# A recommender tower on one core: TensorE work cut into narrow column tiles

**Profile.** One profiled execution on the slowest core, in us unless ns is written; L12 is line 12 of the kernel. 1 busy time (PEld: TensorE's weight loads), 2 busy tenths in 40 slices (PEclk: granted clock), 3 DMA queues, 4 the chain that ended last, 5 costly groups with the idle time before them and its releaser, 6 DMA issues.

```text
span 178.9 us, 9422 instructions
## 1 busy us (share of the span) xinstructions
PE 166.7 (93%) x3983; PEld 121.7 (68%) x3983; DVE 130.4 (73%) x352; ACT 114.4 (64%) x423; POOL 102.4 (57%) x108
## 2 busy tenths in 40 slices
PE   6999989999999999999899999999899999998853
PEld 3385554679687867786778696686667767876632
DVE  4758759765688967787978897879856878889321
ACT  3120726555489877868897797777957697877330
POOL 2777777777777777777777777777775000000000
PEclk9999999999999999999999999999999999999995
DMA  4754745621111111111111111111111000000000
GB/s 106 177 141 163 198 93 156 165 47 33 28 33 26 32 27 29 33 28 31 32 23 32 27 34 32 27 28 33 30 28 29 4 4 5 4 4 5 7 0 2
DMA packets 8257, 8.65 MB, mean 48 GB/s; under 512 B 4158, under 2 KB 4984, under 8 KB 8216
## 3 DMA queue, kind: packets, MB, share of 16 engines
q0 software_dynamic: 3328, 3.41, 10.4%
q1 hardware_dynamic: 4743, 4.59, 8.9%
q10 hardware_dynamic: 144, 0.05, 0.1%
HBM read 8.05 MB, written 0.01 MB: 45 GB/s over the span
## 4 chain that ended last, share of the span: by engine, by line
PE 82%; DVE 8%; ACT 6%; issue 3%; ACTq 0%; DVEq 0%
PE pL L589 10%; PE pM L503 10%; PE pA L515 9%; PE pT L488 9%; PE pZ L531 7%; PE pW L608 6%; PE pT L479 4%; PE pW L621 4%; PE pZ L544 4%; PE pM L419 4%; PE pM L425 2%; PE pW L572 2%; PE pL L572 2%; DVE crossed L1524 2%; PE pW L614 2%
## 5 line engine op out<-in xcount | busy, mean ns | idle before, releaser
L366 POOL DMA_INDIRECT emb<-in_tables,rows_sb x104 | 102.2, 982 | 34.4 <-issue 31.4
L971 ACT ACTIVATE embs<-emb,rstd 128x64 f32<-128x64 f32 x104 | 27.7, 340 | 1.8 <-DVE rstd L1477 1.8
L1487 DVE SCALAR_TENSOR_TENSOR y<-pA,gs_sb,shift 128x1024 f32<-128x1024 f32 (+1 forms) x17 | 21.0, 1232 | 3.4 <-PE pA L515 3.3
L952 ACT ACTIVATE embT<-pT 128x256 f32<-128x256 f32 (+1 forms) x32 | 11.0, 344 | 15.6 <-PE pT L479 15.5
L1513 DVE TENSOR_TENSOR tx<-y,rstd 128x512 f32<-128x512 f32 (+1 forms) x34 | 20.8, 654 | 0.1
L488 PE MATMUL pT<-gram,embT 128*128 128x128 f32 x104 | 19.8, 304 | 1.2 <-ACT embT L952 0.8
L1497 DVE TENSOR_REDUCE ss<-sq 128x32 f32<-128x1024 f32 (+1 forms) x17 | 19.5, 1146 | 0.8 <-ACT sq L987 0.5
L1461 DVE TENSOR_TENSOR prod<-pT,emb 128x256 f32<-128x256 f32 (+1 forms) x32 | 12.1, 378 | 10.1 <-PE pT L488 9.9
L515 PE MATMUL pA<-m_sb,ws_sb 64*128 64x512 f32 (+1 forms) x68 | 18.3, 616 | 0.0
L503 PE MATMUL pM<-mix_sb,embs 64*128 64x96 f32 (+3 forms) x260 | 18.1, 278 | 0.0
L987 ACT ACTIVATE sq<-y 128x1024 f32<-128x1024 f32 (+1 forms) x17 | 17.1, 1004 | 0.9 <-DVE y L1487 0.8
(11 more groups left out here) (106 smaller groups left out, 265.4 us busy)
## 6 DMA issues: line engine op xcount, KB each, us to landing
emb<-in_tables,rows_sb POOLq DMA_INDIRECT x104, 2.6
w_sb<-in_w SPq DMA_DIRECT2D x5, 256.0 KB, 3.2
wl_sb<-in_wl SPq DMA_DIRECT2D x4, 256.0 KB, 4.2
dense_sb<-in_dense SPq DMA_DIRECT2D x1, 512.0 KB, 3.8
w_sb<-in_w SPq DMA_DIRECT2D x1, 512.0 KB
fold_sb<-in_fold SPq DMA_DIRECT2D x1, 256.0 KB
wsi_sb<-in_wsi SPq DMA_DIRECT2D x1, 208.0 KB, 2.4
wd_sb<-in_wd SPq DMA_DIRECT2D x1, 128.0 KB, 4.0
```

The lines of the kernel that those rows point to most:

```text
L366: pool.indirect_dma_start(emb[:, q, pair, D_SPARSE * half:D_SPARSE * (half + 1)], None, tables[:, :], bass.IndirectOffsetOnAxis(rows_sb[:, ...
L971: a = act.activation(embs[:, q % 2, k, cols], emb[:, q, k, cols], ACT.Copy, scale=rstd1[:, r % 2, at:at + 1])
L1487: dve.scalar_tensor_tensor(y2[:, n % 2, 0:2 * u.size].rearrange("e (h b) c -> e h (b c)", h=2), pA[:, :].rearrange("e (h w) -> e h w", h=2 ...
```

**Starting point.**

- median of 3 runs: 180.95 us (180.66 to 182.56)
- the profiled execution's own time: 181.73 us
- its span in the trace: 178.9 us
- TensorE (PE) busy: 166.7 us, 93%, 3983 instructions
- weight loads (PEld) busy: 121.7 us, 68%
- VectorE (DVE) busy: 130.4 us, 73%
- ScalarE (ACT) busy: 114.4 us, 64%
- GpSimd (POOL) busy: 102.4 us, 57%
- mean granted TensorE clock: 0.986
- chain that ended last: PE 82%, DVE 8%, ACT 6%, issue 3%

**Computes.**

```python
e = jnp.stack([tbl_0[ids[:, 0]], ..., tbl_25[ids[:, 25]]], axis=1)      # 512 x 26 x 64
x = layer_norm(dense_t @ Wd.T, gd, bd)                                   # 512 x 128
y = layer_norm(jnp.einsum('bnd,ed->bne', e, Ws), gs, bs)                 # 512 x 26 x 128
y = jnp.einsum('bne,pn->bep', y, Wsi)                                    # 26 -> 32
y = jnp.swapaxes(layer_norm(y, gsi, bsi), 1, 2)
T = jnp.concatenate([x[:, None, :], y], axis=1)                          # 512 x 33 x 128
Z = jnp.einsum('bnd,bmd->bnm', T, T)
z = layer_norm(Z[:, TRIL_I, TRIL_J] @ Wl.T, gl, bl) * mask               # first 384 of 512 kept
h = jnp.concatenate([z, dense_t], axis=1)
h = jnp.maximum(h @ W_top1 + b_top1, 0.0)
h = jnp.maximum(h @ W_top2 + b_top2, 0.0)
return h @ W_top3
```

**Modification.** The turns, the Gram products, the sums and the turns of the last layers write 32 output partitions by one matmul, four to a tile, where one wrote 128; the turns become matmuls by the identity. Mix and projection, two row halves of 64 before, become eight tiles of 64 rows by 32 columns. The calls of TensorE, ScalarE and VectorE come in a new order.

```diff
+COLUMN_GROUPS = [slice(P // 4 * c, P // 4 * (c + 1)) for c in range(4)]
...
# stage_t
-                    mm = pe.transpose(pT[:, P * (k - lo):P * (k - lo + 1)], emb[:, UNITS[n].q, k, :], eye_sb[:, :])
+                    for cols in COLUMN_GROUPS:
+                        mm = pe.matmul(pT[cols, P * (k - lo):P * (k - lo + 1)], emb[:, UNITS[n].q, k, cols], eye_sb[:, :], start=True, stop=True)
...
# stage_u
-                    mm = pe.matmul(pT[:, 2 * P + P * k:2 * P + P * (k + 1)], embT[:, r % 2, P * k:P * (k + 1)],
-                                   gram[:, :], start=True, stop=True)
+                    for c, cols in enumerate(COLUMN_GROUPS):
+                        rows = slice(P * k + P // 4 * c, P * k + P // 4 * (c + 1))
+                        mm = pe.matmul(pT[cols, 2 * P + P * k:2 * P + P * (k + 1)], embT[:, r % 2, rows], gram[:, :],
+                                       start=True, stop=True)
...
# stage_m
-                        mm = pe.matmul(
-                            pM[:, at:at + PROJ * count], embs[rows, u.q % 2, t, :],
-                            mix_sb[rows, col:col + count, :].rearrange("p b c -> p (b c)"),
-                            start=t == segments[0][0], stop=t == segments[-1][0], skip_group_check=True)
+                        for cols in COLUMN_GROUPS:
+                            mm = pe.matmul(
+                                pM[cols, at:at + PROJ * count], embs[rows, u.q % 2, t, cols],
+                                mix_sb[rows, col:col + count, :].rearrange("p b c -> p (b c)"),
+                                start=t == segments[0][0], stop=t == segments[-1][0], skip_group_check=True)
...
# stage_p
-                    mm = pe.matmul(pA[:, 512 * half:512 * half + w], ws_sb[rows, :], m_sb[rows, n % 2, 0:w],
-                                   start=True, stop=True)
+                    for cols in COLUMN_GROUPS:
+                        mm = pe.matmul(pA[cols, 512 * half:512 * half + w], ws_sb[rows, cols], m_sb[rows, n % 2, 0:w],
+                                       start=True, stop=True)
...
# sum_u
-                pe.matmul(pL[:, P:P + 1], same_sb[:, :], uss[:, r:r + 1], start=True, stop=True).then_inc(u_summed, 1)
+                for cols in COLUMN_GROUPS:
+                    mm = pe.matmul(pL[cols, P:P + 1], same_sb[:, cols], uss[:, r:r + 1], start=True, stop=True)
+                mm.then_inc(u_summed, 1)
...
# turn_u; turn_h1 alike
-                pe.transpose(pW[:, 0:P], u_sb[:, :], eye_sb[:, :]).then_inc(u_turned, 1)
+                for cols in COLUMN_GROUPS:
+                    mm = pe.matmul(pW[cols, 0:P], u_sb[:, cols], eye_sb[:, :], start=True, stop=True)
+                mm.then_inc(u_turned, 1)
...
# the list of calls on TensorE, from strip 11 on (the lists of ScalarE and VectorE alike)
             stage_t(11)
-            top2_part(0)
+            turn_u(1)
+            stage_m(4)
+            stage_u(11)
+            top1_part(1)
             permute(2)
-            sum_u(1)
-            stage_u(11)
-            stage_m(4)
+            stage_p(4)
```

More of the change, by code:

```diff
@@ L613, in turn_h1 @@
                 pe.wait_ge(h1_added, r + 1)
-                pe.transpose(pW[:, 2 * P:3 * P], h1_part[:, :], eye_sb[:, :]).then_inc(h1_turned, 1)
+                for cols in COLUMN_GROUPS:
+                    mm = pe.matmul(pW[cols, 2 * P:3 * P], h1_part[:, cols], eye_sb[:, :], start=True, stop=True)
+                mm.then_inc(h1_turned, 1)
             def top2_part(r):
@@ L640, in _ @@
             idle_products(0, 1)
+            transpose_x()
             stage_u(0)
-            transpose_x()
+            idle_products(0, 1)
+            sum_x()
             idle_products(0, 2)
-            sum_x()
-            idle_products(0, 1)
             stage_t(1)
-            idle_products(0, 1)
+            prepare_link(0, 1)
             stage_u(1)
-            prepare_link(0, 1)
             prepare_link(1, 2)
-            idle_products(0, 3)
+            prepare_link(2, 3)
+            prepare_link(3, 4)
             stage_m(0)
@@ L679, in _ @@
             multiply_dense(0)
+            stage_u(6)
             multiply_dense(1)
-            stage_u(6)
+            stage_t(7)
             stage_m(2)
-            stage_t(7)
+            stage_u(7)
             multiply_dense(2)
-            stage_u(7)
+            stage_t(8)
             stage_p(2)
-            stage_t(8)
             multiply_dense(3)
@@ L704, in _ @@
             stage_t(10)
+            link_part(1)
+            turn_h1(0)
+            stage_u(10)
+            top2_part(0)
             stage_z(2)
-            stage_u(10)
-            turn_h1(0)
-            link_part(1)
+            sum_u(1)
             stage_t(11)
-            top2_part(0)
+            turn_u(1)
+            stage_m(4)
+            stage_u(11)
+            top1_part(1)
             permute(2)
-            sum_u(1)
-            stage_u(11)
-            stage_m(4)
-            link_part(2)
@@ L717, in _ @@
-            turn_u(1)
             stage_p(4)
             stage_t(12)
+            turn_h1(1)
+            link_part(2)
+            top2_part(1)
+            stage_u(12)
             stage_z(3)
-            top1_part(1)
-            stage_u(12)
-            turn_h1(1)
             sum_u(2)
+            turn_u(2)
             stage_t(13)
-            top2_part(1)
+            stage_m(5)
             stage_u(13)
+            top1_part(2)
             permute(3)
-            turn_u(2)
-            stage_m(5)
@@ L733, in _ @@
-            top1_part(2)
+            stage_p(5)
+            stage_t(14)
             link_part(3)
             turn_h1(2)
-            stage_p(5)
-            stage_t(14)
             stage_z(4)
+            top2_part(2)
+            stage_m(6)
             stage_u(14)
-            top2_part(2)
-            stage_t(15)
-            stage_m(6)
             turn_u(3)
             sum_u(3)
+            stage_p(6)
+            permute(4)
+            stage_t(15)
+            top1_part(3)
             stage_u(15)
-            permute(4)
@@ L749, in _ @@
-            top1_part(3)
             link_part(4)
+            turn_h1(3)
             stage_t(16)
-            turn_h1(3)
-            stage_p(6)
             top2_part(3)
+            stage_z(5)
+            turn_u(4)
+            stage_u(16)
             sum_u(4)
-            stage_u(16)
-            stage_z(5)
             stage_m(7)
-            turn_u(4)
+            top1_part(4)
             stage_t(17)
-            top1_part(4)
+            stage_p(7)
+            permute(5)
             stage_u(17)
-            permute(5)
@@ L766, in _ @@
             turn_h1(4)
-            stage_p(7)
+            stage_z(6)
             link_part(5)
+            stage_t(18)
             top2_part(4)
-            stage_t(18)
-            stage_z(6)
             stage_u(18)
+            permute(6)
+            sum_u(5)
+            turn_u(5)
+            stage_t(19)
             stage_m(8)
-            stage_t(19)
-            turn_u(5)
-            permute(6)
+            top1_part(5)
             stage_u(19)
-            sum_u(5)
-            top1_part(5)
@@ L782, in _ @@
             stage_p(8)
+            stage_z(7)
             turn_h1(5)
             link_part(6)
+            stage_t(20)
+            stage_m(9)
+            stage_u(20)
             top2_part(5)
-            stage_t(20)
-            stage_z(7)
-            stage_u(20)
+            permute(7)
+            stage_t(21)
             turn_u(6)
             sum_u(6)
-            stage_m(9)
-            stage_t(21)
-            permute(7)
+            stage_p(9)
             stage_u(21)
             top1_part(6)
+            stage_z(8)
@@ L810, in _ @@
             stage_t(23)
-            permute(8)
+            sum_u(7)
+            top1_part(7)
+            link_part(8)
             stage_u(23)
-            top1_part(7)
+            turn_h1(7)
             stage_p(10)
-            link_part(8)
-            turn_h1(7)
             stage_z(9)
+            sum_u(8)
             stage_t(24)
@@ L839, in _ @@
             stage_t(26)
+            stage_m(12)
             permute(10)
+            stage_u(26)
             turn_h1(9)
-            stage_m(12)
-            stage_u(26)
+            link_part(10)
+            stage_t(27)
+            stage_p(12)
             stage_z(11)
-            stage_p(12)
-            stage_t(27)
-            link_part(10)
             top2_part(9)
-            permute(11)
             stage_u(27)
@@ L853, in _ @@
             turn_u(10)
+            permute(11)
             stage_t(28)
@@ L857, in _ @@
             stage_u(28)
+            link_part(11)
+            stage_t(29)
             stage_m(13)
-            link_part(11)
+            stage_u(29)
+            stage_z(12)
+            stage_p(13)
             turn_h1(10)
-            stage_p(13)
-            stage_z(12)
-            stage_t(29)
+            sum_u(11)
+            permute(12)
             top2_part(10)
```

(442 more changed lines are left out.)

54 lines of the change are left out of this document (20 added, 34 removed).

**Effect.** New time over old: 1.173, so slower.

The kernel became much slower: 212.64 us in the median (212.01 to 215.4) against 180.81 us for the kernel before beside it, a ratio of 1.173 (95% interval 1.163 to 1.183). The forecast was 173 us. Executions over 1.5% slower than the fastest of their kernel (here 215.4 us) stay out of the ratios, and without it the kernel after has a median of 212.34 us.

The account below looks back on a forecast made before the run. TensorE was taken as the limit from about 40 to 160 us, not the gathers. Savings of 4, 2.4, 5 and 1.3 us less a 2.4 us loss gave 10 us, 8 for the end: 173 us, range 167 to 179.

Parts of the forecast that it names:

- what TensorE saves there moves the end: From about 40 to 160 us TensorE is the limit; its savings move the end until it catches the gathers, some 13 us later.
- 10 us saved in TensorE's stages: Sum of the forecast's stage savings and losses on TensorE; 8 us of it taken for the end.
- a small issue cost in the mix: Mix of eight tiles at once: 0.67 us a unit, perhaps 0.75 with issue cost.
- Two narrow Gram tiles: Two 128x128 Gram products in column groups: 0.49 us against 0.64, saving 4 us over 52 tiles.
- a sum: One-column sum, four narrow loads side by side: 0.15 us against 0.31, saving 2.4 us over 16.
- the projection: Projection stage: 0.98 us against 1.06, saving 1.3 us.
- two turns: Transposes of two tiles as two-pass products: 0.49 us against 0.37, a loss of 2.4 us; about nothing for a single one.
- the mix, at 0.75: Mix in 64 instructions: perhaps 0.75 us a unit against 1.04, saving 5 us over 17 units.
- these two terms: Gram products, 4 us over 52 tiles, and one-column sums, 2.4 us over 16.
- The rival: Mix and projection: 64x32 tiles only four at a time, 21 us more, about 198 us; slower by over 1%: chance 0.15.
- The new order: Order of calls: follows the new stage durations and gets no term in the sum.

**Why the prediction was wrong.**

**The main cause: TensorE ran short of instructions.** Its program comes in packets of 16 KB, about 256 instructions or at most 128 matmuls with their weight loads. The change raises the matmuls from 3983 to 5963 and so the packets from 31 to 47. In the kernel after they follow at 3.86 us on average and never under 3.34 us, and TensorE often works one off before the next arrives: 28 times after the first 40 us it stops at the same place of the 256 instructions, for 32.8 us in sum, where the time grew by 31.8 us, from 180.81 to 212.64. Each of these stops ends 1.2 to 1.6 us after a packet's transfer has ended. (The stops are counted from one start to the next, so they hold the tail of the matmul before them; as idle time they come to 26.6 us, and some more hides in stretched stages.) With the matmuls in their old forms and the new order kept, the kernel took 179.19 us; with the new forms and the old order 211.95 us and 47 packets; with the mix alone put back to wide tiles 193.57 us (a ratio of 1.069) and 41 packets. A smaller part, at most about 3.4 us by estimate, can be TensorE's granted clock, which fell to its lower level for 3.4 us twice in the kernel after.

**The step that failed** is the one from the sum to the end. The forecast added up 10 us saved in TensorE's stages and took 8 of them for the end, from 181 to 173 us: "what TensorE saves there moves the end". It priced the stages by their time in the array and held the instructions to be free, but for a small issue cost in the mix. The kernel before held a warning: its packets came 4.56 us apart on average and never under 3.60 us. Even with the first at 21 us and the last 5 us before the end, as in the kernel after, 47 packets in 173 us would have had to come every 3.2 us (147 us over 46), a pace that no trace of this case shows.

**The prices of the narrow forms were about right.** Two narrow Gram tiles were forecast at 0.49 us and took 0.44 at their best; a sum 0.15 and 0.17 us; the projection 0.98 and 1.02 us; two turns 0.49 and 0.44 to 0.57 us; the mix, at 0.75, took 0.87 us, which leaves 3 of its 5 us. A sum of the kernel before was priced too high: the forecast took the 0.31 us of one row, but as many others stand at 0.12 us. That narrow forms pay where the instructions keep up is shown by the kernel before with narrow Gram products and sums alone: 4391 matmuls, 35 packets, 178.73 us, a ratio of 0.989 (0.984 to 0.995). The gain in time, 2.1 us, is a third of the 6.4 us that the forecast gave to these two terms, while TensorE's busy time fell by 4.9 us: even there far less reached the end than the eight tenths that the forecast took. TensorE's idle time rose by 2.8 us, 1.7 us of it in two stops that no engine ends.

**The turns did become two passes**, as the forecast had it: 416 matmuls where there were 52 transposes, twice four quarters for each tile. The Trainium skill (TensorEngine Tiling (Array Packing), section Tile-to-Partition Mapping, under Restrictions) says that column tiling rules out the transpose mode for float32 input; the trace shows what the kernel did in its place. Their price in the array is small, 0.44 to 0.57 us for two against 0.37; their 364 additional matmuls are nearly three packets, about 11 us at 3.86 us each, by estimate.

**The rival was the wrong one.** The one way to a slower kernel that the forecast named, at 198 us, was 64x32 tiles running four at a time and not eight. They don't: a projection, sixteen matmuls of 512 elements, takes 1.02 us. By the link stage, 31 ns for a 128-element matmul with four at once, sixteen of four times that length would take 1.98 us, and with eight at once 0.98 us. The rival that came true was not named.

**The new order** got no term. With the old forms it is worth 0.9%: 179.19 us, ratio 0.991 (0.988 to 0.995). With the new forms it makes no clear difference: 212.64 us in the new order, 211.95 us in the old one.

What stays open is why a packet can't come sooner than every 3.3 us or so. At the 28 stops the spacing splits in three: 1.4 us in the median from the end of a packet's transfer to TensorE's next instruction, 1.2 us (1.0 to 1.7) from there to the start of the next packet, and 1.2 us for its transfer; two transfers never overlap. It looks as if the next packet is fetched only once the one before it is begun, but no run tests that. Nor were the turns or the projection put back alone.

**What to carry to other kernels.**

Before splitting matmuls, count instructions: twice the number of matmuls (each has its weight load), over 256, is about the number of packets on the instruction queue. The time planned from the first packet to the last, divided by their number, must stay clearly above the spacing at which they come when late (here some 3.9 us). Here 31 and 35 packets kept up, with two stops at most; 41 and 47 did not, with 18 stops and 27 or 28. A split can pay while the stream has room, as with Gram products and sums alone, and the best candidates are those that save most array time for each instruction added: these two saved 4.9 us of busy time for 408 matmuls more, the mix some 3 us for 780, by estimate from its pieces in the chain. Idle time of TensorE that ends in "issue" on lines that the change didn't touch, together with a longer row of the instruction queue, is the mark of it.

**What the runs showed of the hardware that was not expected.**

- TensorE's instruction stream has a rate: with 47 packets it gave one per 3.86 us, in the old order one per 3.82 us, that is about 15 ns for an instruction and 30 ns for a matmul with its weight load (3.86 us over 256 and over 128). Short bursts run far above it: the 1024 pair products of the kernel before kept the array busy for 13.8 us, 13.5 ns each with their weight loads.
- The stops stand at position 193 of 256 in the three kernels that had many of them (28, 27 and 18), whatever was running, and end 1.2 to 1.6 us after a packet's transfer has ended.
- A part of a stop hides in busy time: a projection that takes 1.02 us showed as 1.97 us with a packet's end inside.
- In the kernel after the granted clock fell to 1.2 GHz twice before the end, at 89.0 us behind a stop of 1.81 us at 86.70 us, and at 184.6 us behind one of 1.39 us at 182.73 us; after a stop of 1.72 us at 99.32 us it did not fall. A projection in the first of these stretches took 1.89 us in place of 1.02.
